# A two-layer graph network on one Trainium2 core: constants through one transfer and a spreading product, batch 1's statistics ahead of batch 0's second dots, the last product in parts

## The chip, the core and the metric

The kernel runs on one core of one Trainium2 chip. The metric is the device time of one execution in microseconds, as the median of several runs. A profiled execution gives a trace of every instruction. Engines are called as in the profile: PE (matrix products; PEld is its weight load), DVE (vector), ACT (scalar functions), POOL (GpSimd) and SP, which here only issues transfers.

## The reference, cut to what matters

There are B = 8 batches. Each has a feature matrix x (1024 x 128) and an adjacency matrix adj (1024 x 1024) of zeros and ones.

```python
h = maximum(_layernorm(x), 0.0)
x = x + _L0_gnn_ref(h, adj, W0, a, bias_a, bias_W)      # attention layer
h = maximum(_layernorm(x), 0.0)
x = x + _L1_gnn_ref(h, adj, W1, bias, prelu_a)          # graph layer, PReLU

# _L0_gnn_ref
XW = X @ W ; s_j = XW . a[:f] ; s_i = XW . a[f:]
den = exp(s_i[:, :, None] + s_j[:, None, :] + bias_a)
num = A @ den ; att = where(num != 0, den / num, 0) ; H = A @ (att @ XW) + bias_W

# _L1_gnn_ref
graph_o = adj @ (clip @ W.T) + bias
return where(graph_o >= 0, graph_o, prelu_a * graph_o)
```

The exponential of a sum is a product, so the attention layer splits: with E_i = exp(s_i) as a vector, num is (A E_i) times a row factor. The kernel never forms the 1024 x 1024 attention matrix.

## The kernel before, in words

A batch's 1024 rows lie as 8 rows for each of 128 partitions, in tiles of 128 x 8 x 128. Each batch b goes through these steps (names of functions in `build`, with their lines):

- `stats1` (L353, DVE) takes the moments of x and the negated mean `nm1`; `variance1` (L222, POOL) takes the inverse root `rs1`; `relu_centred` (L554, ACT) writes `r1`, eight activations.
- `dots(b, 0)` and `dots(b, 1)` (L365, DVE) multiply `r1` with the projected attention vectors, which `set_up` (L697, PE) left in the bank `WA`. `row_exponents` (L373) and `column_exponents` (L378) follow on DVE, the exponentials on ACT, `e_parts` (L266) on POOL, and `column_weights` (L386, DVE) writes `w`.
- `row_sums` (L708, PE) is A times E_i into the bank `R`: 64 products of 3 columns over four chunks of adj. `column_sums` (L731) sums `r1` with the weights `w`, `turn_sum` (L740) transposes the sum by way of ACT (`copy_sum` L609, `keep_turned` L615, which writes `hs`), and `spread_projection` (L744) multiplies `hs` with W0 into `S`.
- `g_parts` (L390, DVE) divides, and calls its result g; the text writes g(b) for it. `weighted` (L721, PE) is A times g into `Q`; `add_attention` (L409, DVE) forms x1 from `Q`, `S` and `xb`, which is x plus bias_W (`add_bias` L273, POOL); `stats2` and `moments2` (L428) or `variance2` (L238) and `root2` (L259) prepare the second norm.
- `normalise` (L579) and `upper_part` (L588) on ACT write the normed h and its upper half `hi`; `lower_part` (L279, POOL) writes the rest, `lo`. `product` (L748, PE) is A times (hi + lo) into the two banks of `GT`, 32 matmuls of 512 columns each; `copy_product` (L593, ACT) copies them to `gt`.
- `project` (L779, PE) multiplies `gt` with W1 into `Y`; `negative` (L598, ACT), `scale_negative` (L450, DVE) and `add_positive` (L457, DVE) are the PReLU and the residual; `store` writes a batch out.

The engines run programs of their own, in the order in which their blocks call these functions, and meet at semaphores only. This order is written out by hand: the first three batches at the start of each block, then a loop over t from 3, in which PE does batch t's sums, batch t-1's product and batch t-2's projection, and then the last batch. Transfers on SP's queue go in the order of L192 to L207; one transfer of x is 512 KB, and a chunk of adj is 1 MB, with four chunks a batch. A ring of three batches of adj keeps SP from running further ahead. Between the chunks of batch 1, PE does products without a use (`keep_warm` L704).

In the last batch `last_parts` (L39) cuts the output in three: rows 0 to 3 of each partition, 4 to 5 and 6 to 7. The product of the last batch is made in two halves of columns (h = 0, 1), in the order of L837 to L843, and the parts are projected at L844 to L848 (`project_last` L770).

## Time and profile before

| | us |
|---|---|
| median of three timed runs | 150.33 |
| lowest and highest of them | 149.06 and 153.1 |
| the profiled execution's own time | 149.02 |
| its span, from the first to the last instruction | 146.9 |
| PE busy | 122.7 |
| DVE busy | 116.9 |
| POOL busy | 87.7 |
| ACT busy | 80.8 |

The span leaves out 2.1 us that the execution has around its instructions. The busy times overlap, and they are sums over the whole span; what a stage waits for is read from the rows of that stage. All times of instructions in this document are counted from the start of the span.

### The profile page before, as it was taken

The page shows a single profiled execution, that of the slowest core. Times are in us where ns is not written, and L with a number is a line of the kernel's source. Part 1 is how long each engine was busy: PE and PEld are TensorE (multiplying, and loading weights), DVE is VectorE, ACT ScalarE, POOL GpSimd, SP SyncE. Part 2 cuts the span into 40 slices and gives each one's busy share as a digit, 9 for nine tenths or more (in the row PEclk, how much of TensorE's full clock was granted, in tenths as well). Part 3 has the DMA queues.
Part 4 walks back from the last instruction along what each step waited for, and adds up shares of the span by engine and source line. Part 5 has one row for each costly group of instructions (what it writes and reads, how often), then busy time and mean ns, then how long its engine had stood idle before and what let it go on. Part 6 is the DMA issues. An engine that isn't in the chain of part 4 may idle for free.

```text
span 146.9 us, 4452 instructions
## 1 busy us (share of the span) xinstructions
PE 122.7 (84%) x1592; PEld 79.8 (54%) x1605; DVE 116.9 (80%) x620; ACT 80.8 (55%) x215; POOL 87.7 (60%) x165
## 2 busy tenths in 40 slices
PE   0307289996998999499999999999999999999960
PEld 0205273555387547394488448844974596437450
DVE  2478588999986999869968999899989738982643
ACT  4241600698637814892189529934992467493350
POOL 0251577796787579977766978787878506440000
PEclk9999999999699999659999999999999999999997
...
GB/s 136 420 434 426 272 426 409 427 417 428 402 261 422 419 243 252 417 424 203 0 297 365 429 349 351 370 424 178 366 400 423 74 143 145 2 0 143 32 110 143
DMA packets 7652, 42.54 MB, mean 290 GB/s; under 512 B 848, under 2 KB 1488, under 8 KB 3536
## 3 DMA queue, kind: packets, MB, share of 16 engines
...
q8 instruction: 12, 0.20, 0.5%
q14 instruction: 8, 0.07, 0.1%
...
## 4 chain that ended last, share of the span: by engine, by line
PE 63%; DVE 17%; DMA 10%; issue 3%; ACT 2%; SPq 2%; DVEq 0%; ACTq 0%
PE GT L759 33%; DMA weights_sb<-weights 10%; PE Y L784 10%; PE Q L727 9%; PE R L716 6%; DVE st_sb L360 3%; DVE x_sb L418 3%; PE S L746 2%; DVE st_sb L425 2%; DVE px_sb L454 2%; PE S L736 2%; DVE out_sb L462 2%; ACT r_sb L559 1%; SPq L184 1%; DVE prod_sb L369 1%
## 5 line engine op out<-in xcount | busy, mean ns | idle before, releaser
L759 PE MATMUL GT<-adj_sb,hi_sb 128*128 128x512 bf16 x128 | 35.5, 403 | 0.0
L759 PE MATMUL GT<-adj_sb,lo_sb 128*128 128x512 bf16 x128 | 33.9, 387 | 0.0
L369 DVE SCALAR_TENSOR_TENSOR prod_sb<-r_sb,WA 128x128 f32<-128x128 f32 x128 | 28.0, 281 | 3.9 <-ACT r_sb L559 3.8
L584 ACT ACTIVATE h_sb<-x_sb,nb_sb,rs_sb 128x128 f32<-128x128 f32 x64 | 26.2, 481 | 4.5 <-POOL nb_sb L264 4.5
L282 POOL TENSOR_TENSOR lo_sb<-h_sb,hi_sb 128x512 f16<-128x512 f32 x14 | 16.2, 1159 | 12.6 <-ACT hi_sb L591 12.1
L559 ACT ACTIVATE r_sb<-x_sb,nm_sb 128x128 f32<-128x128 f32 x64 | 19.5, 388 | 6.6 <-DVE nm_sb L363 6.1
L276 POOL TENSOR_TENSOR xb_sb<-x_sb,rows_sb 128x512 f32<-128x512 f32 x16 | 20.4, 1280 | 2.3 <-DVE g_sb L407 1.8
L759 PEld LDWEIGHTS GT<-adj_sb,hi_sb 128*128 128x128 f16 x128 | 12.7, 100 | 16.0 <-issue 2.1
L759 PEld LDWEIGHTS GT<-adj_sb,lo_sb 128*128 128x128 f16 x128 | 12.2, 97 | 16.5 <-issue 0.5
L716 PE MATMUL R<-e_sb,adj_sb 128*128 128x3 bf16 x512 | 15.2, 165 | 5.7 <-POOL e_sb L271 5.0
L716 PEld LDWEIGHTS R<-e_sb,adj_sb 128*128 128x128 bf16 x512 | 14.5, 98 | 8.7 <-issue 7.6
L418 DVE SCALAR_TENSOR_TENSOR x_sb<-S,q_sb,xb_sb 128x128 f32<-128x128 f32 x64 | 17.9, 342 | 0.5 <-PE S L746 0.2
L784 PE MATMUL Y<-weights_sb,gt_sb 128*128 128x128 f32 x120 | 16.6, 284 | 1.1 <-issue 0.2
L784 PEld LDWEIGHTS Y<-weights_sb,gt_sb 128*128 128x128 f32 x120 | 16.5, 200 | 0.8
L596 ACT ACTIVATE gt_sb<-GT 128x512 f32<-128x512 f32 x16 | 9.6, 597 | 12.3 <-PE GT L759 12.3
L454 DVE SCALAR_TENSOR_TENSOR px_sb<-neg_sb,nal_sb,x_sb 128x512 f32<-128x512 f32 (+1 forms) x17 | 12.1, 713 | 5.0 <-ACT neg_sb L607 3.0
L727 PE MATMUL Q<-g_sb,adj_sb 128*128 128x3 bf16 x512 | 14.4, 165 | 1.3 <-DVE g_sb L407 1.3
L360 DVE BATCH_NORM_STATS2 st_sb<-x_sb 128x6 f32<-128x128 f32 x64 | 13.1, 278 | 2.8 <-DMA x_sb<-x 2.8
L727 PEld LDWEIGHTS Q<-g_sb,adj_sb 128*128 128x128 bf16 x512 | 14.3, 99 | 1.9 <-DVE g_sb L407 1.8
L577 ACT ACTIVATE ej_sb<-s_sb 128x8 f32<-128x8 f32 x8 | 1.7, 209 | 23.3 <-DVE s_sb L384 23.3
L425 DVE BATCH_NORM_STATS2 st_sb<-x_sb 128x6 f32<-128x128 f32 x64 | 14.0, 281 | 0.5
L236 POOL TENSOR_TENSOR rs_sb<-dv_sb,root_sb 128x8 f32<-128x8 f32 x8 | 13.1, 1641 | 0.6
...
## 6 DMA issues: line engine op xcount, KB each, us to landing
...
out<-out_sb SPq DMA_DIRECT2D x2, 128.0 KB, 1.9
rows_sb<-rows SPq DMA_DIRECT2D x1, 128.5 KB, 13.9
weights_sb<-weights SPq DMA_DIRECT2D x1, 128.0 KB, 14.7
```

The source lines that it names most:

```text
L276: tt(xb_sb[b % RING][:, half(h), :], x_sb[b % X_RING][:, half(h), :], bw_sb.unsqueeze(1).broadcast_to((P, HT, F)), ALU.add).then_inc(xb_re ...
L282: tt(lo_sb[s][:, half(h), :], h2_sb[:, half(h), :], hi_sb[s][:, half(h), :], ALU.subtract).then_inc(lo_pool, 1)
L360: ins = nc.vector.bn_stats(st[:, u, :], x_sb[b % X_RING][:, u, :])
L369: ins = stt(prod_sb[:, u, :], r1_sb[b % X_RING][:, u, :], ROOT / 2.0, WA[:, i, :], ALU.mult, ALU.mult, accum_out=dots_sb[:, i, u:u + 1])
L418: ins = stt(x1_sb[b % X1_RING][:, u, :], S[:, 0:F], q_sb[:, u:u + 1], xb_sb[b % RING][:, u, :], ALU.mult, ALU.add)
L425: ins = nc.vector.bn_stats(st2_sb[b % RING][:, u, :], x1_sb[b % X1_RING][:, u, :])
L559: ins = run(r1_sb[s][:, u, :], x_sb[b % X_RING][:, u, :], ACT.Relu, scale=2.0, bias=nm1_sb[s][:, u:u + 1])
L584: ins = run(h2_sb[:, u, :], x1_sb[b % X1_RING][:, u, :], ACT.Relu, scale=rs2_sb[s][:, u:u + 1], bias=nb2_sb[s][:, u:u + 1])
L716: ins = mm(R[:, 4 * u:4 * u + PARTS], adj_hi[s][:, u, c, :], e3_hi[b % RING][:, c, :], start=(c == 0), stop=(c == T - 1))
L727: ins = mm(Q[:, 4 * u:4 * u + PARTS], adj_hi[s][:, u, c, :], g3_hi[b % RING][:, c, :], start=(c == 0), stop=(c == T - 1))
L759: ins = mm(GT[:, h, :], (hi_sb, lo_sb)[part][b % RING][:, c, :], adj_hi[b % ADJ_RING][:, HT * h:HT * (h + 1), c, :], start=(c == 0 and par ...
L784: ins = mm(Y[:, h, F * u:F * (u + 1)], gt_sb[:, P * (HT * h + u):P * (HT * h + u + 1)], w1t_sb, start=False, stop=(u == HT - 1))
```

## The change

Four places change.

1. Constants. Before, three transfers brought them: `proj` (69 KB, ACT's queue), `rows` (two biases and the slope, spread to 128 partitions by the transfer, 128.5 KB, SP's queue) and `weights` (128 KB, SP's queue). Now `weights` (128 x 394 numbers, 197 KB) holds all matrices and comes on ACT's queue, and `row` is one row of 257 numbers. PE spreads the row by a product with a row of ones into `GT`, and ACT copies it to `rows_sb`.
2. The start. On DVE `stats1(1)` goes ahead of `dots(0, 1)`, and `column_exponents(1)` ahead of `add_attention(0, 0)`. On ACT `relu_centred(1)` goes ahead of `column_exponentials(0)`. On POOL the four `add_bias` calls of batches 0 and 1 move up. PE does 4 products fewer of `keep_warm`.
3. Batches 0 and 3. `negative(0, 0)` and `scale_negative(0, 0)` move up; `stats1(4)` goes ahead of `finish(0, 1)`; and in the turn t = 3 alone ACT does `keep_turned(3)` ahead of `relu_centred(4)`.
4. The end. The last product's first half of columns is finished before its second half is begun. The second half is made in three parts (2, 1 and 1 blocks of 128 columns) in banks of their own, each copied and projected by itself.

The core of the diff:

```diff
-    last_parts = (slice(0, HT), slice(HT, HT + HT // 2), slice(HT + HT // 2, T))
+    last_parts = (slice(0, HT), slice(HT, T - 2), slice(T - 2, T - 1), slice(T - 1, T))
...
+        gt_last = (GT[:, 0, :], GT[:, 1, :], Q, S)
+        y_last = (Y[:, 0, :], Y[:, 1, :], R, WA[:].rearrange("p i f -> p (i f)"))
...
-            sp.dma_start(rows_sb[:], rows.broadcast_to((P, 2 * F + 1))).then_inc(rows_in, 16)
-            sp.dma_start(weights_sb[:], weights).then_inc(weights_in, 16)
...
             variance1(0)
             e_parts(0)
+            pool.wait_ge(rows_ready, 1)
+            add_bias(0, 0)
             variance1(1)
+            add_bias(0, 1)
             e_parts(1)
-            pool.wait_ge(rows_in, 16)
             pool.wait_ge(g_ready, 1)
-            add_bias(0, 0)
-            add_bias(0, 1)
+            add_bias(1, 0)
+            add_bias(1, 1)
             set_up_bias()
             root2(0, 0)
-            add_bias(1, 0)
             root2(0, 1)
             lower_part(0, 0)
             variance1(2)
-            add_bias(1, 1)
             lower_part(0, 1)
...
             row_exponents(0)
+            stats1(1)
             dots(0, 1)
             column_exponents(0)
             column_weights(0)
-            stats1(1)
             dots(1, 0)
             row_exponents(1)
             g_parts(0)
             dots(1, 1)
+            column_exponents(1)
             add_attention(0, 0)
             stats2(0, 0)
             moments2(0, 0)
-            column_exponents(1)
             column_weights(1)
...
             dots(3, 0)
+            scale_negative(0, 0, half(0))
             attend(2)
             row_exponents(3)
             dots(3, 1)
             column_exponents(3)
-            scale_negative(0, 0, half(0))
+            add_positive(0, 0, half(0), y[:, half(0), :])
             column_weights(3)
-            add_positive(0, 0, half(0), y[:, half(0), :])
+            stats1(4)
             finish(0, 1)
-            stats1(4)
...
-            act.dma_start(proj_sb[:], proj).then_inc(proj_in, 16)
+            act.dma_start(weights_sb[:], weights).then_inc(weights_in, 16)
+            act.dma_start(row_sb[:], rows).then_inc(row_in, 16)
...
             relu_centred(0)
+            act.wait_ge(rows_done, 1)
+            run(rows_sb[:], GT[:, 0, 0:2 * F + 1], ACT.Copy).then_inc(rows_ready, 1)
             row_exponentials(0)
+            relu_centred(1)
             column_exponentials(0)
             copy_sum(0)
             keep_turned(0)
-            relu_centred(1)
...
             for t in range(3, B):
+                if t == 3:
+                    keep_turned(t)
                 at(relu_centred, t + 1)
-                keep_turned(t)
+                if t > 3:
+                    keep_turned(t)
...
-            copy_product(b, 0)
-            copy_product(b, 1)
-            for i, part in enumerate(last_parts):
-                negative_last(i, part)
+            copy_last(0)
+            negative_last(0, last_parts[0])
+            copy_last(1)
+            copy_last(2)
+            negative_last(1, last_parts[1])
+            copy_last(3)
+            negative_last(2, last_parts[2])
+            negative_last(3, last_parts[3])
...
+                mm(GT[:, 0, 0:2 * F + 1], one_sb[:], row_sb[:], start=True, stop=True).then_inc(rows_done, 1)
...
+            def product_last(i, blocks):
+                b, t = B - 1, last_parts[i]
+                for c in blocks:
+                    for part in range(2):
+                        ins = mm(of_last(gt_last, i), (hi_sb, lo_sb)[part][b % RING][:, c, :], adj_hi[b % ADJ_RING][:, t, c, :],
+                                 start=(c == 0 and part == 0), stop=(c == T - 1 and part == 1))
...
             row_sums(1, range(0, 1))
+            keep_warm(2)
+            row_sums(1, range(1, 2))
             keep_warm(5)
-            row_sums(1, range(1, 2))
-            keep_warm(6)
             row_sums(1, range(2, 3))
...
             product(b, 0, range(0, HT))
-            product(b, 1, range(0, HT))
             project(b - 1, 0)
             project(b - 1, 1)
             product(b, 0, range(HT, T))
-            product(b, 1, range(HT, T))
...
+            for i in range(1, len(last_parts)):
+                product_last(i, range(0, HT))
             project(b, 0)
-            pe.wait_ge(gt_ready, 2 * b + 2)
-            since(pe, out_ready, 2 * b)
-            project_last(1, Y[:, 1, :])
-            project_last(2, R)
+            product_last(1, range(HT, T))
+            product_last(2, range(HT, T))
+            pe.wait_ge(out_ready, 2 * b)
+            project_last(1)
+            product_last(3, range(HT, T))
+            project_last(2)
+            project_last(3)
```

How the instructions stand on two engines (lines are those of the kernel that the rows are of).

DVE at the start, before: from the first dots of batch 0 (`r1_sb0`) to the first step of g(0) on `R`.

```order
L369 SCALAR_TENSOR_TENSOR prod_sb,dots_sb<-r1_sb0,WA 128x128 x8
L376 TENSOR_TENSOR s_sb<-dots_sb,rs1_sb0 128x8
L369 SCALAR_TENSOR_TENSOR prod_sb,dots_sb<-r1_sb0,WA 128x128 x8
L380 TENSOR_TENSOR sj_sb<-dots_sb,rs1_sb0 128x8
L384 TENSOR_TENSOR s_sb<-sj_sb,proj_sb 128x8
L388 SCALAR_TENSOR_TENSOR w_sb0<-ej_sb,rs1_sb0 128x8
L360 BN_STATS st1_sb1<-x_sb1 128x6 x8
L363 SCALAR_TENSOR_TENSOR nm1_sb1<-st1_sb1 128x8
L369 SCALAR_TENSOR_TENSOR prod_sb,dots_sb<-r1_sb1,WA 128x128 x8
L376 TENSOR_TENSOR s_sb<-dots_sb,rs1_sb1 128x8
L395 TENSOR_REDUCE gv_sb<-R 128x8
```

The same stretch after the change.

```order
L376 SCALAR_TENSOR_TENSOR prod_sb,dots_sb<-r1_sb0,WA 128x128 x8
L383 TENSOR_TENSOR s_sb<-dots_sb,rs1_sb0 128x8
L367 BN_STATS st1_sb1<-x_sb1 128x6 x8
L370 SCALAR_TENSOR_TENSOR nm1_sb1<-st1_sb1 128x8
L376 SCALAR_TENSOR_TENSOR prod_sb,dots_sb<-r1_sb0,WA 128x128 x8
L387 TENSOR_TENSOR sj_sb<-dots_sb,rs1_sb0 128x8
L391 TENSOR_TENSOR s_sb<-sj_sb,weights_sb 128x8
L395 SCALAR_TENSOR_TENSOR w_sb0<-ej_sb,rs1_sb0 128x8
L376 SCALAR_TENSOR_TENSOR prod_sb,dots_sb<-r1_sb1,WA 128x128 x8
L383 TENSOR_TENSOR s_sb<-dots_sb,rs1_sb1 128x8
L402 TENSOR_REDUCE gv_sb<-R 128x8
```

The statistics and `nm1_sb1` of batch 1 moved ahead of batch 0's second dots; `w_sb0` is now behind them.

ACT at the turn t = 3, before: `hr_sb` and `hs_sb` are batch 3's, `r1_sb1` is batch 4's, `x1_sb2` batch 2's.

```order
L596 ACTIVATE gt_sb<-GT 128x512 x2
L612 ACTIVATE hr_sb<-S 128x128
L559 ACTIVATE r1_sb1<-x_sb1,nm1_sb1 128x128 x8
L617 ACTIVATE hs_sb<-S 128x1
L584 ACTIVATE h2_sb<-x1_sb2,nb2_sb0,rs2_sb0 128x128 x4
```

After the change.

```order
L601 ACTIVATE gt_sb<-GT 128x512 x2
L623 ACTIVATE hr_sb<-S 128x128
L628 ACTIVATE hs_sb<-S 128x1
L565 ACTIVATE r1_sb1<-x_sb1,nm1_sb1 128x128 x8
L589 ACTIVATE h2_sb<-x1_sb2,nb2_sb0,rs2_sb0 128x128 x4
L596 ACTIVATE hi_sb0<-h2_sb 128x512
```

The eight activations of `r1_sb1` went behind `hs_sb`.

ACT at the end, before: `gt_sb` are the last batch's copies of the product, the last three `neg_sb` its parts.

```order
L601 ACTIVATE neg_sb<-Y 128x512 x2
L596 ACTIVATE gt_sb<-GT 128x512 x2
L607 ACTIVATE neg_sb<-Y 128x512
L607 ACTIVATE neg_sb<-Y 128x256
L607 ACTIVATE neg_sb<-R 128x256
```

After the change.

```order
L612 ACTIVATE neg_sb<-Y 128x512 x2
L607 ACTIVATE gt_sb<-GT 128x512
L618 ACTIVATE neg_sb<-Y 128x512
L607 ACTIVATE gt_sb<-GT 128x256
L607 ACTIVATE gt_sb<-Q 128x128
L618 ACTIVATE neg_sb<-Y 128x256
L607 ACTIVATE gt_sb<-S 128x128
L618 ACTIVATE neg_sb<-R 128x128
L618 ACTIVATE neg_sb<-WA 128x128
```

Copies of parts (from `GT`, `Q` and `S`) now alternate with the negatives of parts (from `Y`, `R` and `WA`).

## Rows read from the trace of the kernel before

**Rows 1.** Page, part 4: shares of the span in the chain that ended last.

```profile
PE GT L759 33%; DMA weights_sb<-weights 10%; PE Y L784 10%; PE Q L727 9%; PE R L716 6%; DVE st_sb L360 3%; DVE x_sb L418 3%; PE S L746 2%; DVE st_sb L425 2%; DVE px_sb L454 2%; PE S L736 2%; DVE out_sb L462 2%; ACT r_sb L559 1%; SPq L184 1%; DVE prod_sb L369 1%
```

**Rows 2.** Busy time by stretch: from:to, length, engines (instructions), PEclk, DMA share, GB/s.

```profile
36.00:38.00 2.00, 2.00 (x20) 0.87 (x17) 1.83 (x10) 1.67 (x7) 1.14 (x3) 0.51 1.01 422
...
60.00:62.00 2.00, 0.25 (x1) 0.25 (x2) 1.63 (x13) 2.00 (x9) 1.92 (x3) 0.50 1.02 422
...
80.00:100.00 20.00, 19.82 (x227) 12.10 (x228) 19.08 (x108) 12.24 (x34) 16.57 (x34) 1.00 0.98 388
```

**Rows 3.** Timeline of the start: start, length, engine, line, operation, [idle before <-releaser].

```profile
10.71 0.20 POOL L271 TENSOR_TENSOR e_sb<-e_sb 128x8 f32<-128x8 f32 x1
...
12.45 0.17 DVE L388 SCALAR_TENSOR_TENSOR w_sb<-ej_sb,rs_sb 128x8 f32<-128x8 f32 x1 [0.28 <-ACT ej_sb L577]
12.53 1.64 DVE L360 BATCH_NORM_STATS2 st_sb<-x_sb 128x6 f32<-128x128 f32 x8
...
12.67 1.08 PE L736 MATMUL S<-r_sb,w_sb 128*32 128x128 f32 x16 [0.67 <-DVE w_sb L388]
...
14.60 0.57 PE L716 MATMUL R<-e_sb,adj_sb 128*128 128x3 bf16 x16
...
14.84 2.43 ACT L559 ACTIVATE r_sb<-x_sb,nm_sb 128x128 f32<-128x128 f32 x8
...
18.41 0.17 DVE L395 TENSOR_REDUCE gv_sb<-R 128x8 f32<-128x24 f32 x1
...
18.94 0.80 PE L746 MATMUL S<-weights_sb,hs_sb 128*128 128x128 f32 x2 [2.52 <-DMA weights_sb<-weights]
...
19.47 0.17 DVE L407 TENSOR_TENSOR g_sb<-g_sb 128x8 f32<-128x8 f32 x1
```

**Rows 4.** Issues of the first 30 us: KB each, us from issue to landing.

```profile
weights_sb<-weights SPq DMA_DIRECT2D x1, 128.0 KB, 14.7
```

**Rows 5.** Timeline around g(1), DVE, POOL and PE.

```profile
29.33 1.16 POOL L282 TENSOR_TENSOR lo_sb<-h_sb,hi_sb 128x512 f16<-128x512 f32 x1
...
29.59 0.93 DVE L363 SCALAR_TENSOR_TENSOR nm_sb<-st_sb 128x8 f32<-128x8 f32 x1
...
30.45 0.21 POOL L227 TENSOR_TENSOR dv_sb<-st_sb 128x8 f32<-128x8 f32 x1
...
33.23 1.26 POOL L276 TENSOR_TENSOR xb_sb<-x_sb,rows_sb 128x512 f32<-128x512 f32 x1
33.26 1.26 DVE L407 TENSOR_TENSOR g_sb<-g_sb 128x8 f32<-128x8 f32 x1
...
34.58 1.79 PE L727 MATMUL Q<-g_sb,adj_sb 128*128 128x3 bf16 x64 [1.34 <-DVE g_sb L407]
```

**Rows 6.** Timeline of the turn t = 3, and of DVE at g(4).

```profile
58.57 1.05 PE L784 MATMUL Y<-weights_sb,gt_sb 128*128 128x128 f32 x8
...
59.20 2.44 ACT L559 ACTIVATE r_sb<-x_sb,nm_sb 128x128 f32<-128x128 f32 x8 [2.30 <-DVE nm_sb L363]
...
60.26 0.17 DVE L407 TENSOR_TENSOR g_sb<-g_sb 128x8 f32<-128x8 f32 x1
...
61.75 0.79 PE L746 MATMUL S<-weights_sb,hs_sb 128*128 128x128 f32 x2 [2.13 <-ACT hs_sb L617]
...
76.16 0.18 DVE L395 TENSOR_REDUCE gv_sb<-R 128x8 f32<-128x24 f32 x1 [1.17 <-PE R L716]
```

**Rows 7.** The chain that ended last, in order of time: start, length, what.

```profile
41.51 1.72 PE R L716 x64
...
64.47 1.91 PE Y L784 x8
...
130.21 3.56 PE GT L759 x15
...
135.98 3.61 PE GT L759 x16
...
144.12 0.42 DVE out_sb L462
```

More of the change, by code:

```diff
@@ L26, in since, with build @@
         eng.wait_ge(signal, count)
-def build(nc, x, adj, proj, rows, weights, out):
+def build(nc, x, adj, weights, rows, out):
     B, N, F = x.shape
@@ L113, in build @@
         hs_sb = sb("hs_sb", [P, 1])
-        proj_sb = sb("proj_sb", [P, F + 2 + T])
-        w0t_sb, a_sb, ba_sb = proj_sb[:, 0:F], proj_sb[:, F:F + 2], proj_sb[:, F + 2:F + 2 + T]
+        weights_sb = sb("weights_sb", [P, 3 * F + 2 + T])
+        w0t_sb, w0_sb, w1t_sb = (weights_sb[:, F * i:F * (i + 1)] for i in range(3))
+        a_sb, ba_sb = weights_sb[:, 3 * F:3 * F + 2], weights_sb[:, 3 * F + 2:3 * F + 2 + T]
+        row_sb = sb("row_sb", [1, 2 * F + 1])
+        one_sb = sb("one_sb", [1, P])
         rows_sb = sb("rows_sb", [P, 2 * F + 1])
         bw_sb, b1_sb, al_sb = rows_sb[:, 0:F], rows_sb[:, F:2 * F], rows_sb[:, 2 * F:2 * F + 1]
-        weights_sb = sb("weights_sb", [P, 2 * F])
-        w0_sb, w1t_sb = weights_sb[:, 0:F], weights_sb[:, F:2 * F]
         b1r_sb = sb("b1r_sb", [P, 2, F])
@@ L169, in build, with of_last @@
         q_done, gt_done, y_done = sem("q_done"), sem("gt_done"), sem("y_done")
+        gt_last = (GT[:, 0, :], GT[:, 1, :], Q, S)
+        y_last = (Y[:, 0, :], Y[:, 1, :], R, WA[:].rearrange("p i f -> p (i f)"))
+        def of_last(banks, i):
+            t = last_parts[i]
+            return banks[i][:, 0:F * (t.stop - t.start)]
         block = ctx.enter_context(nc.Block())
@@ L545, in _ @@
                 scale_negative(t, i, part)
-                add_positive(t, i, part, y[:, part, :] if i < 2 else r_last)
+                add_positive(t, i, part, of_last(y_last, i).rearrange("p (u f) -> p u f", f=F))
         @block.scalar
@@ L596, in copy_product, with copy_last @@
                 run(gt_sb[:, 512 * h:512 * (h + 1)], GT[:, h, :], ACT.Copy, scale=ROOT / H_SCALE).then_inc(gt_ready, 1)
+            def copy_last(i):
+                b, t = B - 1, last_parts[i]
+                act.wait_ge(gt_done, 2 * b + i + 1)
+                act.wait_ge(y_done, 2 * b)
+                run(gt_sb[:, P * t.start:P * t.stop], of_last(gt_last, i), ACT.Copy, scale=ROOT / H_SCALE).then_inc(gt_ready, 1)
             def negative(b, h):
@@ L606, in negative_last @@
                 since(act, px_ready, 2 * (b - 1) + (2 if i else 1))
-                run(neg_sb[:, t, :], y[:, t, :] if i < 2 else r_last, ACT.Relu, scale=-1.0).then_inc(neg_ready, 1)
+                run(neg_sb[:, t, :], of_last(y_last, i).rearrange("p (u f) -> p u f", f=F), ACT.Relu, scale=-1.0).then_inc(neg_ready, 1)
             def copy_sum(b):
@@ L646, in _ @@
             column_exponentials(2)
+            negative(0, 0)
             copy_sum(2)
-            negative(0, 0)
             keep_turned(2)
@@ L685, in _ @@
             negative(b - 1, 1)
-            copy_product(b, 0)
-            copy_product(b, 1)
-            for i, part in enumerate(last_parts):
-                negative_last(i, part)
+            copy_last(0)
[6 more added lines that the diff above has]
+            negative_last(3, last_parts[3])
             for s in range(RING):
-                act.wait_ge(out_stored[s], 16 * (len(range(s, B, RING)) + (2 if s == (B - 1) % RING else 0)))
+                act.wait_ge(out_stored[s], 16 * (len(range(s, B, RING)) + (len(last_parts) - 1 if s == (B - 1) % RING else 0)))
         @block.tensor
```

35 lines of the change are left out of this document (20 added, 15 removed).

## The prediction

> **What bounds the kernel now.** I read the chain of waits first: it runs through PE's products, and a tenth of the span is one transfer, `weights_sb` [rows 1]. Then the busy time by stretch. From 80 to 100 us PE is busy 19.82 of 20 us and DVE 19.08, at full clock [rows 2]. So the loop is bound by PE with DVE close behind it, and nothing in the loop from t = 4 on is edited. Whatever the change gives or takes must come from three places outside it: the start up to g(1), the turn t = 3, and the end. In the same view two stretches show a granted clock near 0.5, which is 1.2 GHz and not 2.4: 36 to 38 us and 60 to 62 us [rows 2]. Ahead of each PE stood idle, 1.34 us for g(1) [rows 5] and 2.13 us for `hs` of batch 3 [rows 6]. Last I read the timeline of each place, for what ends its waits.
>
> **The start: constants.** The matrix transfer landed 14.7 us after its issue [rows 4], and PE's spreading product waited 2.52 us for it, until 18.94 [rows 3]. But g(0) was ready only at 19.47 + 0.17 = 19.64, and that product ends at 19.74. The 10% of the chain thus hides a chain almost as long through DVE: removing the transfer alone gives 0.1 us. In exchange 197 KB instead of 69 KB travel beside the first x. At 422 GB/s [rows 2] the 128 KB more are 0.3 us, between 0 (if x is served first) and 0.3 us on everything that hangs on x. I take 0.15. The spreading of `row` (a product and one ACT copy, after `relu_centred(0)`) lies in time in which both engines wait, and costs nothing on the path.
>
> **The start: g(0).** The first end to look at is `w(0)`, not g(0), since PE has `column_sums(0)` and `turn_sum(0)` queued ahead of the second half of `row_sums(0)`. Before, w(0) came at 12.45, the column sums at 12.67 and the third chunk at 14.60 [rows 3]. Now ACT does `relu_centred(1)` (2.43 us) before the exponential that w(0) needs. Step by step: `e_parts(0)` ends on POOL at 10.91 [rows 3], where `add_bias(0, 0)` now starts, until 12.2. DVE's statistics of x(1) would let nm(1) run at 11.7. But a small DVE operation that falls into a big POOL operation ends with it: nm(2) started at 29.59 and took 0.93 us, to the end of `lower_part` at 30.49; g(1)'s last step started at 33.26, behind `add_bias` at 33.23, and took 1.26 us instead of 0.17 [rows 5]. So nm(1) ends at 12.2. `relu_centred(1)` then ends at 14.7, the exponential at 14.9 (0.21), w(0) starts at 14.85 to 14.9, 2.4 us later than before. Column sums to third chunk took 1.93 us, and two chunks take 0.57 each [rows 3]: R is complete at 18.1, and g(0), which DVE is now free to begin at once, starts 0.3 us before its old 18.41. With 0.15 for x the gain left is 0.15 us. What was meant to be an earlier g(0) is eaten by a later w(0).
>
> **From g(0) to g(1).** `column_exponents(1)` now runs at 21.2, and POOL then does the two `add_bias(1, .)` (2 x 1.26 us from g(0) on, to 22.1). Its operations read two tensors in SBUF, as nm(2) did. I expect them held until 22.1, so x1(0, 0) comes 0.8 us late. In return w(1) and x1(0, 1) come without waiting for the exponential; at nm(2) some 0.2 us of delay remains. The collision at g(1) repeats itself: POOL's `variance1(2)` starts where nm(2) is released, at 30.45, and its next operation came 2.78 us later, at 33.23; DVE's last step of g(1) came 2.81 us after the same point [rows 5]. Both stay, only that POOL's operation is now `lower_part` (1.16 us) and no longer `add_bias` (1.26 us). So g(1) gains 0.1 and loses 0.2. Four `keep_warm` products fewer take nothing from the path, since PE still waits for g(1). Sum of the start: -0.15 + 0.1 = 0 to the nearest tenth, between -1.2 us (neither lock is met and g(1) is free) and +1.3 us.
>
> The Trainium skill, "SBUF — State Buffer", section "SBUF: two separate sides", says that the port pair of VectorE and GpSimd is an exclusive lock: an operation of VectorE with two SBUF inputs and one of GpSimd that reads SBUF go one after the other, first come first served. By that rule, the trace agrees: nm(2) paid 0.76 us and the last step of g(1) 1.09 us over a usual 0.17. Without the rule, g(0) would start 0.5 us earlier still and the total would be 144.8 and not 145.3.
>
> **The turn t = 3.** `spread_projection(3)` waited until 61.75 for `hs`, since ACT did eight activations (2.44 us from 59.20) ahead of `keep_turned(3)` [rows 6]. With that order turned, `hs` comes soon after PE's `project(1, 0)`, which ends at 59.62. What is late next is g(3), on DVE: ready at 60.43 before [rows 6]. `stats1(4)` has moved ahead of `finish(0, 1)`, so nm(4) is not in the way, but px and out of `finish(0, 1)` are, and the two `add_bias(3, .)` of POOL (2.5 us) can hold g(3)'s small steps. I take 60.6. `weighted(3)` then starts at 60.6 instead of 61.75 + 0.79 = 62.54: -1.9 us. PE's idle time shrinks from 2.13 us to about 0.6, so I expect no fall of the clock: `project(1, 1)` takes 1.05 us and not 1.91 [rows 6, 7], and the issue gap of 0.24 ahead of it goes: -1.1. ACT gets to `normalise(2, 0)` 0.5 us earlier (hs at 58.6, r1(4) to 61.1), so `hi` of batch 2 is there at 63.4, as PE is. DVE is the cover that may fail: at g(4) it was ready 1.17 us ahead of PE [rows 6], and `row_exponents(4)` can be held by `add_bias(4, 0)`. I give back 0.3. Sum -2.7, between -1.2 (DVE late by a lock at g(3) or ahead of `attend(3)`) and -3.1. `scale_negative(0, 0)` (0.75 us) moves into DVE's wait for Q(2) and frees 0.7 us of DVE later, ahead of w(3), which PE takes only behind the 32 products of batch 1: no gain by itself.
>
> **The end.** In the old order, 8 of the 16 products that run from 130.21 on [rows 7] belong to batch 7's second half of columns and stand ahead of its first half. Now they come behind: `project(7, 0)` can run 8 products earlier. 16 products take 3.61 us [rows 7], so 1.8 us. Its ACT and DVE work (0.6 + 0.75 + 0.69 us) starts 1.8 us earlier. What is late next are the parts. PE has 3 x 16 narrower products in place of 16. By columns alone they cost the same 3.6 us; by number, at the 27 ns of a 3-column product (1.72 us for 64, [rows 7]), no less than 1.3 us and, at 226 ns each, no more than 10.8. The nearest is the price by columns plus a little each; I take 3.9. The last part then leaves PE at about 142.1, ACT's negative ends at 142.4, px and out of 128 columns (some 0.25 each) at 143.3. Before, the last out ended at 144.54 [rows 7], held by DVE's chain of six operations. That is -1.2; one more transfer to issue on SP (0.33 to 0.4 us) does not stand last. I take -1.1, between -1.6 and +0.5.
>
> The Trainium skill, "TensorE: Matmul & The Clock Gate", section "Back-to-back issue gap", gives N / 2.4 + 2.5 ns from one warm matmul to the next; by that the 48 products would cost 3.5 us and the end -1.3. The trace shows 226 ns at 512 columns, 10 ns above it.
>
> **Sum.** 149.02 (the profiled execution) + 0 - 2.7 - 1.1 = 145.2 or, with the unrounded start, 145.3. The median of the runs shown is 1.3 us above the profiled execution and the lowest 0.04, so I forecast 145.6 for a median. 2% of 149 is 3.0 us, about what a measurement of this kernel tells from no change.
>
> **The rivals.**
> - A: w(0) is locked out. w(0) starts 2.65 to 2.7 us after nm(1) is released. POOL's `add_bias(0, 1)` starts 2.78 us after it, by the same distance as in [rows 5]. The two are 0.1 us apart. If POOL is first, w(0) ends with `add_bias`, 1.1 us later, and column sums, R and g(0) with it: 146.7. For it: the same race was lost by 0.03 us at 33.26. Against: the computed order.
> - B: the turn t = 3 gives half. A lock holds g(3), or `row_exponents(4)`, for a whole `add_bias`, PE idles over 1 us again and the clock falls again: -1.2 instead of -2.7, 147.1.
> - C: the first fall of the clock goes too. From 36.37 to 41.51 us [rows 5, 7] 16 products took 5.14 us; at full clock they take 3.6. If g(1) is not locked, PE's idle time shrinks by 1.1 us and this stretch may stay at 2.4 GHz: 145.6 - 1.5 = 144.1.
> - D, the slow side: fewer `keep_warm` products leave PE less busy ahead of batch 0's product, and it runs at 1.2 GHz from 29 us on, through both halves and into batch 1's. A product costs 0.43 instead of 0.226 us; with 32 of them slow beyond those that are slow already, the loss is 6.5 us: 152.1, which is slower by 2%. It decides from about 31 such products. Against it: PE still works from 19 us on with few gaps, and the clock came back after both falls.
>
> **How the numbers follow.** Forecast 0.48 (its own range 144.6 to 146.6), A 0.17, B 0.16, C 0.13, D 0.06. Leaving D and the far end of C out gives 143.7 to 148.2. Faster by over 2%: most of the forecast (0.40), all of C, 0.07 of A and B: 0.60. Slower by over 2%: D, 0.06. Within 2%: the rest, 0.34.
>
> **What would show it.** Right: w(0) near 14.9 us, g(0) done near 19.5, g(1)'s last step over 1 us long, no idle PE over 1 us and clock 1.00 around 60 us, the last out some 1.2 us nearer to `negative` of the first part. Wrong: g(0) done before 19 us or after 20.5, a granted clock near 0.5 after 58 us, or turns from t = 4 on longer than 14.1 us (PE's steps at 76.16 and at the turns behind it), which would make DVE the bound.

## The result: about 1% faster, less than half of what was forecast

The changed kernel takes 148.79 us as a median of 20 executions (146.3 to 151.91), the kernel before, on the same chip, 150.06 (148.29 to 154.92): 0.85% less. The ratio is 0.9875 with a 95% interval of 0.9835 to 0.9915. Here and below medians are over all executions, while ratios leave out the slow ones, those over 1.5% above the fastest of their kernel, which are 13 of the changed kernel's 20. The forecast was 145.6, with a range of 143.7 to 148.2, so the median lies above the range. The profiled execution took 147.84 us (span 145.5); the sum of the prediction for it was 145.3. So 2.5 us are to be found.

How the two profiles stand against each other, in starts of `weighted` (bank Q) and of other marks, us:

| mark | before | changed | gain so far |
|---|---|---|---|
| Q of batch 0 | 19.7 | 19.5 | 0.2 |
| Q of batch 1 | 34.6 | 35.3 | -0.7 |
| Q of batch 3 | 62.3 | 60.8 | 1.5 |
| Q of batch 4 | 77.8 | 75.8 | 2.0 |
| Q of batch 5 | 91.93 | 91.56 | 0.4 |
| Q of batch 7 | 119.8 | 119.6 | 0.2 |
| end of the last out | 144.54 | 143.45 | 1.1 |

The chain that ended last no longer has the transfer of [rows 1]:

```profile
PE GT L783 34%; PE Y L818 8%; PE Q L751 7%; PE R L740 7%; ACT r_sb L565 5%; DVE prod_sb L376 4%; PE S L760 4%; DVE st_sb L367 3%; DVE x_sb L425 3%; DMA x_sb<-x 3%; PE Y L815 2%; DVE st_sb L432 2%; DVE out_sb L469 2%; PE GT L730 2%; DVE px_sb L461 1%
```

**The start.** The timeline of the changed kernel's DVE, POOL and PE, against [rows 3] (start, length, engine, line, operation, idle before):

```profile
11.12 1.28 POOL L283 TENSOR_TENSOR xb_sb<-x_sb,rows_sb 128x512 f32<-128x512 f32 x1
...
15.16 1.27 POOL L283 TENSOR_TENSOR xb_sb<-x_sb,rows_sb 128x512 f32<-128x512 f32 x1
```

```profile
11.95 0.48 DVE L370 SCALAR_TENSOR_TENSOR nm_sb<-st_sb 128x8 f32<-128x8 f32 x1
...
15.04 0.17 DVE L395 SCALAR_TENSOR_TENSOR w_sb<-ej_sb,rs_sb 128x8 f32<-128x8 f32 x1 [0.55 <-ACT ej_sb L582]
...
18.22 0.18 DVE L402 TENSOR_REDUCE gv_sb<-R 128x8 f32<-128x24 f32 x1 [1.08 <-PE R L740]
...
21.15 0.94 DVE L387 TENSOR_TENSOR sj_sb<-dots_sb,rs_sb 128x8 f32<-128x8 f32 x1
```

nm(1) stayed until `add_bias(0, 0)` ended at 12.40; w(0) came at 15.04, 0.12 us ahead of `add_bias(0, 1)`. The race of rival A was won by that much, and in all the later profiles with this order w(0) stands at 14.9 to 15.0 too. g(0) is done at 19.45, in spite of a w(0) that comes 2.6 us later.

**From g(0) to g(1)** stands what the prediction missed. PE, changed kernel:

```profile
22.94 2.29 PE L730 MATMUL GT<-adj_sb,ones_sb 128*128 128x512 bf16 x5
25.08 0.56 PE L740 MATMUL R<-e_sb,adj_sb 128*128 128x3 bf16 x16
26.48 1.08 PE L760 MATMUL S<-r_sb,w_sb 128*32 128x128 f32 x16 [0.84 <-DVE x_sb L425]
27.50 2.31 PE L730 MATMUL GT<-adj_sb,ones_sb 128*128 128x512 bf16 x5
29.61 2.34 PE L783 MATMUL GT<-adj_sb,hi_sb 128*128 128x512 bf16 x8
...
32.83 0.55 PE L740 MATMUL R<-e_sb,adj_sb 128*128 128x3 bf16 x16
...
35.30 1.78 PE L751 MATMUL Q<-g_sb,adj_sb 128*128 128x3 bf16 x64 [0.78 <-DVE g_sb L414]
```

```profile
33.41 0.18 DVE L402 TENSOR_REDUCE gv_sb<-R 128x8 f32<-128x24 f32 x1 [1.16 <-PE R L740]
33.63 0.77 DVE L405 SCALAR_TENSOR_TENSOR gv_sb<-gv_sb 128x8 f32<-128x8 f32 x1
...
35.07 0.17 DVE L414 TENSOR_TENSOR g_sb<-g_sb 128x8 f32<-128x8 f32 x1
```

In this stretch PE starts at half pace in both kernels: the five products of 512 columns from 22.94 on take 2.14 us to the start of what follows, 0.43 us each, and before the five from 21.94 on 2.10 us. Before, PE had its full pace by 26.98, where `column_sums(1)` took 0.64 us. In the changed kernel, with four `keep_warm` products fewer, PE runs dry at 25.6, waits 0.84 us, and is still at half pace behind the wait: `column_sums(1)` takes 1.08 us, and the next five products take 2.11 us (27.50 to 29.61) where 5 x 0.226 = 1.13 would do. R of batch 1 is complete 1.3 us later than before (its last chunk starts at 32.83, before at 31.55), and DVE waits 1.16 us for it before g(1). Part of this comes back: a POOL operation held one step of g(1) in both kernels, the last one before (1.26 us), and here only the rest of it falls on the second step (0.77 us). So Q of batch 1 is 0.7 us late. The granted clock stands at 1.00 in this stretch; the pace shows only in the lengths.

**The turn t = 3**, against [rows 6]:

```profile
56.83 0.19 DVE L370 SCALAR_TENSOR_TENSOR nm_sb<-st_sb 128x8 f32<-128x8 f32 x1
56.94 1.83 DVE L461 SCALAR_TENSOR_TENSOR px_sb<-neg_sb,nal_sb,x_sb 128x512 f32<-128x512 f32 x1
...
60.62 0.17 DVE L414 TENSOR_TENSOR g_sb<-g_sb 128x8 f32<-128x8 f32 x1
62.80 1.20 DVE L383 TENSOR_TENSOR s_sb<-dots_sb,rs_sb 128x8 f32<-128x8 f32 x1
```

```profile
59.23 0.17 ACT L628 ACTIVATE hs_sb<-S 128x1 f32<-128x1 f32 x1 [1.63 <-PE S L766]
59.30 2.45 ACT L565 ACTIVATE r_sb<-x_sb,nm_sb 128x128 f32<-128x128 f32 x8
```

```profile
60.84 1.78 PE L751 MATMUL Q<-g_sb,adj_sb 128*128 128x3 bf16 x64 [0.30 <-DVE g_sb L414]
...
62.70 1.05 PE L818 MATMUL Y<-weights_sb,gt_sb 128*128 128x128 f32 x8
64.09 1.97 PE L783 MATMUL GT<-adj_sb,hi_sb 128*128 128x512 bf16 x8 [0.34 <-ACT hi_sb L596]
```

The last three starts were at 62.34, 64.47 and 66.18 before. `hs` is there at 59.4; what ends PE's wait is g(3), as forecast, at 60.79 (forecast 60.6, and with the 0.7 us of the start 61.3). nm(4), which ACT awaited until 59.20 before, now comes at 57.02.

**Then the clock.** Busy time by stretch (length, PE, PEld, DVE, ACT, POOL, PEclk, DMA share, GB/s), and PE there:

```profile
60.00:62.00 2.00, 1.70 (x50) 1.51 (x50) 1.74 (x16) 2.00 (x7) 1.75 (x6) 1.00 1.02 426
62.00:78.00 16.00, 15.41 (x227) 10.24 (x224) 15.42 (x82) 12.00 (x33) 13.85 (x24) 1.00 0.81 312
78.00:80.00 2.00, 2.00 (x10) 1.31 (x9) 1.93 (x7) 2.00 (x7) 1.86 (x2) 0.54 1.04 428
```

```profile
75.84 1.77 PE L751 MATMUL Q<-g_sb,adj_sb 128*128 128x3 bf16 x64
77.47 0.38 PE L815 MATMUL Y<-b1p_sb,ones_sb 128*128 128x512 bf16 x1
77.69 1.46 PE L818 MATMUL Y<-weights_sb,gt_sb 128*128 128x128 f32 x8
78.94 3.23 PE L783 MATMUL GT<-adj_sb,hi_sb 128*128 128x512 bf16 x8
```

The fall of 60 to 66.6 us is gone, and another has come at 78.2, where the kernel before had none: eight products take 3.2 us instead of 1.97, and 1.6 of the 2.0 us gained are lost by Q of batch 5.

**The end**, against [rows 7]: PE's narrow products and DVE's last steps.

```profile
135.59 0.27 PE L798 MATMUL GT<-adj_sb,hi_sb 128*128 128x256 bf16 x1
...
136.50 0.22 PE L798 MATMUL Q<-adj_sb,hi_sb 128*128 128x128 bf16 x1
...
136.96 0.22 PE L798 MATMUL S<-adj_sb,hi_sb 128*128 128x128 bf16 x1
...
137.43 0.38 PE L815 MATMUL Y<-b1p_sb,ones_sb 128*128 128x512 bf16 x1
```

```profile
139.36 0.75 DVE L461 SCALAR_TENSOR_TENSOR px_sb<-neg_sb,nal_sb,x_sb 128x512 f32<-128x512 f32 x1 [2.99 <-ACT neg_sb L618]
...
143.16 0.29 DVE L469 SCALAR_TENSOR_TENSOR out_sb<-WA,px_sb 128x128 f32<-128x128 f32 x1
```

8 products of 256 columns take 0.91 us and 16 of 128 columns 0.93 (135.59, 136.50, 137.43): 1.84 for a half, 3.7 for both, as by columns alone; 3.9 was taken. From the start of Q of batch 7 to the end of the last out it is 24.71 us before and 23.85 now: 0.9 us.

### The profile page after: what moved, and what is told of

Its sections match the earlier page's. It is cut to its first block, busy times and chain, and to the rows that moved or that the text cites. A ratio compares the mean times of both kernels' runs of the same rounds, so it can differ in the third digit from the quotient of the medians.

```text
span 145.5 us, 4538 instructions
## 1 busy us (share of the span) xinstructions
PE 126.1 (87%) x1636; PEld 81.5 (56%) x1636; DVE 119.7 (82%) x623; ACT 81.8 (56%) x219; POOL 88.0 (60%) x165
## 4 chain that ended last, share of the span: by engine, by line
PE 67%; DVE 20%; ACT 6%; DMA 3%; issue 2%; DVEq 0%
PE GT L783 34%; PE Y L818 8%; PE Q L751 7%; PE R L740 7%; ACT r_sb L565 5%; DVE prod_sb L376 4%; PE S L760 4%; DVE st_sb L367 3%; DVE x_sb L425 3%; DMA x_sb<-x 3%; PE Y L815 2%; DVE st_sb L432 2%; DVE out_sb L469 2%; PE GT L730 2%; DVE px_sb L461 1%
## 5 line engine op out<-in xcount | busy, mean ns | idle before, releaser
L783 PE MATMUL GT<-adj_sb,hi_sb 128*128 128x512 bf16 x120 | 33.7, 417 | 0.3 <-ACT hi_sb L596 0.3
L783 PE MATMUL GT<-adj_sb,lo_sb 128*128 128x512 bf16 x120 | 31.1, 389 | 0.0
L783 PEld LDWEIGHTS GT<-adj_sb,hi_sb 128*128 128x128 f16 x120 | 12.1, 102 | 16.7 <-issue 4.4
L783 PEld LDWEIGHTS GT<-adj_sb,lo_sb 128*128 128x128 f16 x120 | 11.6, 97 | 15.7 <-issue 0.8
L740 PE MATMUL R<-e_sb,adj_sb 128*128 128x3 bf16 x512 | 14.9, 165 | 3.9 <-POOL e_sb L278 3.9
L461 DVE SCALAR_TENSOR_TENSOR px_sb<-neg_sb,nal_sb,x_sb 128x512 f32<-128x512 f32 (+2 forms) x18 | 13.4, 746 | 3.7 <-ACT neg_sb L618 3.5
L818 PEld LDWEIGHTS Y<-weights_sb,gt_sb 128*128 128x128 f32 x120 | 16.0, 194 | 0.6
L601 ACT ACTIVATE gt_sb<-GT 128x512 f32<-128x512 f32 x14 | 8.4, 598 | 8.8 <-PE GT L783 8.8
```

Source lines behind the costliest of these rows:

```text
L740: ins = mm(R[:, 4 * u:4 * u + PARTS], adj_hi[s][:, u, c, :], e3_hi[b % RING][:, c, :], start=(c == 0), stop=(c == T - 1))
L783: ins = mm(GT[:, h, :], (hi_sb, lo_sb)[part][b % RING][:, c, :], adj_hi[b % ADJ_RING][:, HT * h:HT * (h + 1), c, :], start=(c == 0 and par ...
L818: ins = mm(Y[:, h, F * u:F * (u + 1)], gt_sb[:, P * (HT * h + u):P * (HT * h + u + 1)], w1t_sb, start=False, stop=(u == HT - 1))
```

## The experiments

The theory after the result: the misses are (1) the `keep_warm` products, 0.7 us, and (2) a fall of TensorE's clock that moved and did not go; the gain at t = 3 comes from the order of `stats1(4)`. The rivals: the early `hs` brings the gain; the old start was better; the end brings less than it seems; the new fall is made by the new order. There are twelve runs in three lots, each lot on a chip of its own with the kernel before beside it (medians 149.32, 150.11 and 150.52): the four runs from e1 to e4, the four from a1 to e6, and the last four. Places and distances within a run are of its one profiled execution.

**e1_end_alone**: before, with the new constants and the new end. All orders of the start and of batches 0 and 3 go back:

```diff
-            keep_warm(2)
-            row_sums(1, range(1, 2))
             keep_warm(5)
+            row_sums(1, range(1, 2))
+            keep_warm(6)
...
-                if t == 3:
-                    keep_turned(t)
                 at(relu_centred, t + 1)
-                if t > 3:
-                    keep_turned(t)
+                keep_turned(t)
```

> The changed kernel with the start, batch 0's early negative and the turn t = 3 in the order of before: only the constants and the end are new. Theory 1 (the end gives what was worked out, 1.1 us, and the constants nothing): ratio to before 0.992 to 0.994, last output of DVE ending 1.0 to 1.2 us earlier against the start of batch 6's product than before, and w(0) near 12.6 us. Rival (PE's narrower products cost more than their columns, and the saving of the changed kernel comes from elsewhere): ratio 0.998 or more.

149.36 us, ratio 0.9982 (0.9945 to 1.002), where the rival had its ratio. The last out ends 23.84 us behind Q of batch 7 (120.6), as in the changed kernel and 0.9 less than before, so the rival's reason is not borne out. But that Q comes 0.8 us later than before, of which 0.2 to 0.3 stand at Q of batches 0 and 1 already and the rest comes from batch 4 on. The 0.9 us of the end are read from profiles; no time of a whole execution shows them.

**e2_no_hs**: the changed kernel, `keep_turned(3)` back behind the eight activations (the second half of the diff above).

> The changed kernel with keep_turned(3) behind relu_centred(4) again. Theory 1 (the early hs takes 2 us off the way to batch 4's weighted product, and a later fall of the clock, at 78 us, gives 1.6 us of it back): PE idle for over 1.5 us near 60 us with a fall of the clock there, none at 78 us, and a ratio to before of about 0.992, only 0.4 us worse than the changed kernel (0.9875). Rival (the early hs brings its 2 us to the end, and the fall at 78 us belongs to something else): ratio near 1.0, 2 us worse than the changed kernel.

146.98 us, ratio 0.9849 (0.9813 to 0.9886): the early `hs` brings nothing. Neither the idle time over 1.5 us nor the fall near 60 us that was expected is there. ACT at the turn t = 3 in this kernel:

```profile
56.37 2.44 ACT L565 ACTIVATE r_sb<-x_sb,nm_sb 128x128 f32<-128x128 f32 x8
58.71 0.15 ACT L628 ACTIVATE hs_sb<-S 128x1 f32<-128x1 f32 x1
58.76 1.64 ACT L589 ACTIVATE h_sb<-x_sb,nb_sb,rs_sb 128x128 f32<-128x128 f32 x4
```

With `stats1(4)` ahead of `finish(0, 1)` the mean of batch 4 is there at 55.9, ACT begins at once and is through with the eight activations before `hs` could be computed. The product of batch 2 starts 27.95 us behind Q of batch 1 (62.53 - 34.58), in the changed kernel 28.79 (64.09 - 35.30). Of these 0.8 us 0.4 stand ahead of Q of batch 2 already (10.56 against 10.96), where the first fall starts earlier, at 35.3 and not at 37.2. The other 0.4 belong to the early `hs`: from Q of batch 2 on it is 17.39 against 17.83, since in the changed kernel PE waits 0.34 us for `hi` behind the later activations. At Q of batch 4 they are gone: 29.55 against 29.58, as PE here waits 0.56 us for batch 4's `hs`. So the early `hs` neither gives nor costs anything in the end.

This kernel has the changed kernel's `keep_warm` too, and yet PE is at full pace behind the same wait, and Q of batch 1 starts at 34.58:

```profile
26.41 0.64 PE L757 MATMUL S<-r_sb,w_sb 128*32 128x128 f32 x16 [0.86 <-DVE x_sb L425]
26.98 1.30 PE L727 MATMUL GT<-adj_sb,ones_sb 128*128 128x512 bf16 x5
```

**e3_old_start**: the changed kernel with the old orders of the start on DVE, ACT and POOL, and the old `keep_warm` (5, 6, 5).

> The changed kernel with the start of before (order of DVE, ACT and POOL in batches 0 and 1, and 5, 6, 5 products of keep_warm); the constants, the turn t = 3 and the end are new. Theory 1 (the new start costs 0.7 us): weighted(1) starts near 34.6 us and not at 35.3, ratio to before 0.982 to 0.985. Rival (the start is made up for later, since DVE is ahead there): ratio as the changed kernel, 0.987 to 0.989.

147.61 us, ratio 0.9892 (0.9829 to 0.9954). Q of batch 0 at 19.9, of batch 1 at 36.1 and not at 34.6 as expected (PE waits 2.08 us for g(1), since two steps of g(1) are held, 1.16 and 1.07 us, and not one), of batch 3 at 62.7. The old start is not better: with the same `keep_warm`, Q of batch 1 stands at 34.8, 34.9 and 36.1 with it (g2, e1, e3) and at 34.7, 34.5 and 34.7 with the new one (e4, b1, b2), and the interval of the total includes the changed kernel's ratio.

**e4_warm_back**: the changed kernel with the old `keep_warm` alone (the first half of the diff above).

> The changed kernel with 5, 6 and 5 products of keep_warm instead of 2, 5 and 5. Theory 1 (with four products fewer PE goes over to its full pace some 4 us later, at 30.4 us and not at 26, and this is why the second half of row_sums(1) is late): the products of hi at 29 us follow each other every 0.23 us from the first on, g(1)'s first step starts 0.5 to 1.2 us before 33.4, and weighted(1) before 34.9. Rival (PE is late at g(1) because column_sums(1) waits for x1(0, 1) until 26.5 us and five products of keep_warm stand behind it): weighted(1) stays at 35.2 or later.

147.01 us, ratio 0.9842 (0.9811 to 0.9872). PE does not run dry ahead of `column_sums(1)`, and the pace holds:

```profile
26.83 0.64 PE L760 MATMUL S<-r_sb,w_sb 128*32 128x128 f32 x16
27.40 1.31 PE L730 MATMUL GT<-adj_sb,ones_sb 128*128 128x512 bf16 x5
29.01 1.98 PE L783 MATMUL GT<-adj_sb,hi_sb 128*128 128x512 bf16 x8 [0.30 <-ACT hi_sb L596]
...
34.66 1.79 PE L751 MATMUL Q<-g_sb,adj_sb 128*128 128x3 bf16 x64 [1.10 <-DVE g_sb L414]
```

Q of batch 1 starts at 34.66 instead of 35.30, which is the missing 0.7 us. The price is that of the late full pace. That the four products missing from `keep_warm` are its cause is likely and not certain. With 2, 5 and 5 of them `column_sums(1)` took 1.08 us in five of seven profiles (changed, a1, a2, f1, g1) and 0.64 in two, e2 and e6, whose Q of batch 1 starts at 34.6 and 34.5. With 5, 6 and 5 it took 0.64 to 0.75 in all seven. The time of the whole does not part the two: e2 has 146.98 us and e4 147.01.

**a1_again** and **a2_again**: the changed kernel twice more, unedited, one execution each.

> The changed kernel once more, unedited, for the place of the clock's falls. If the second fall (at 78 to 82 us in the first profile of it) is set by the order of the instructions, it comes again at the product of the turn t = 4, between 76 and 82 us. If it is set by something outside the kernel's order, it lies at another turn or is missing, and the time then moves by the 1.5 us that one fall costs. The starts of the products (Q of batch 3 at 60.8, R of batch 4 at 72.0) should repeat to 0.2 us under either theory, since they come before it.

> The same kernel a third time, for the same question: with the order as the cause, the falls lie where they lay in both earlier profiles; with another cause, three profiles show at least two places for the second one.

147.84 and 149.18 us. The order of instructions does not fix the place of the falls. The first begins at 36 to 37 us in all three profiles; the second at 78.2, at 64.0 and at 63.4 us, and a2_again has a third at 94.1. Busy time by stretch, a2_again:

```profile
64.00:66.00 2.00, 2.00 (x6) 0.68 (x5) 1.97 (x9) 2.00 (x7) 1.90 (x2) 0.50 1.00 422
94.00:97.00 3.00, 2.78 (x7) 1.00 (x8) 2.96 (x17) 1.57 (x4) 2.75 (x6) 0.53 1.04 434
78.00:81.00 3.00, 3.00 (x28) 1.95 (x25) 2.64 (x12) 3.00 (x9) 2.47 (x3) 1.00 1.03 426
```

Where both fell alike they repeat to 0.5 us (Q of batch 3 at 60.8, 60.6, 60.3). The mean clock of an execution counts the falls: 0.977 with two, 0.960 with three. Of the first 20 executions of the changed kernel 7 had 0.960, 9 had 0.976 or more; of the kernel before 43 of the 56 executions of the three lots have 0.958 to 0.962, in the profile shown one fall at 36 and one of double length at 60. So the profile of the changed kernel is one of its better draws.

**f1_filled_wait**: six products without a use in PE's wait for g(1).

```diff
+            def fill_wait(n):
+                for i in range(n):
+                    mm(Y[:, i % 2, :], ones_sb[:], adj_hi[0][:, 0:HT, i % T, :], start=True, stop=True)
...
             spread_projection(1)
+            fill_wait(6)
             weighted(1)
```

> The changed kernel with six products without a use in PE's wait for g(1), ahead of `weighted(1)` (512 columns each, 0.23 us at full clock, 1.4 us in all, about as long as the wait). If PE's idle time of over 1 us before `weighted(1)` is what makes the clock fall near 37 us, the fall goes or comes later and the time is up to 1.5 us less than the changed kernel's. If the fall comes from something else that stands before it (the gaps of the whole start), it stays at 37 to 41 us and the time is the same within 0.3 us, or 0.3 us more if the last of the six ends behind g(1).

147.14 us (146.93 to 147.46, four executions, each with a clock of 0.988, one fall), ratio 0.9812 (0.9746 to 0.9879). The fall at 37 us is gone; one comes at 47.

**e6_old_end**: the changed kernel with the old end (its `last_parts` of three, and the orders of ACT and PE in the last batch as before).

```diff
-    last_parts = (slice(0, HT), slice(HT, T - 2), slice(T - 2, T - 1), slice(T - 1, T))
+    last_parts = (slice(0, HT), slice(HT, HT + HT // 2), slice(HT + HT // 2, T))
...
+            product(b, 1, range(0, HT))
             project(b - 1, 0)
             project(b - 1, 1)
             product(b, 0, range(HT, T))
-            for i in range(1, len(last_parts)):
-                product_last(i, range(0, HT))
+            product(b, 1, range(HT, T))
```

> The changed kernel with the end of before: one product in two halves of columns, three parts, and the first four products of each half ahead of batch 6's projection. If the new end is worth 0.9 to 1.1 us, as in the comparison of the two traces and in the run of the end alone, the last out stands 0.9 to 1.1 us later behind the start of batch 7's Q than in the changed kernel (24.7 to 24.9 us instead of 23.85), and the ratio to before is 0.994 or more instead of 0.9875. If part of that is bought back by the projection of batch 6 ahead of the product (PE idles less there), it is under 0.5 us.

149.72 us as a median of ten executions (146.51 to 150.79). Its profile, of 147.43 us, has the last out 24.71 us behind Q of batch 7 (118.14 to 142.85): 0.9 us, as expected. The time of the whole says nothing on 0.9 us here, since the ten executions have from one to four falls.

**g1_hs_without_stats**: the changed kernel with the early `hs`, and with the old order of `stats1(4)` and of batch 0's PReLU.

```diff
-            scale_negative(0, 0, half(0))
             attend(2)
...
-            add_positive(0, 0, half(0), y[:, half(0), :])
+            scale_negative(0, 0, half(0))
             column_weights(3)
-            stats1(4)
+            add_positive(0, 0, half(0), y[:, half(0), :])
             finish(0, 1)
+            stats1(4)
```

> The changed kernel with the old order of `negative(0, 0)`, `scale_negative(0, 0)`, `add_positive(0, 0)` and `stats1(4)`, and still with batch 3's `hs` ahead of the eight activations of batch 4. If the early `hs` is what brings the gain at t = 3, Q of batch 3 starts 25.5 us behind Q of batch 1, as in the changed kernel, and the ratio stays at 0.9875. If the gain comes from `stats1(4)` and early `hs` alone only swaps places, ACT waits for batch 4's mean as before (until 59.2) and does `normalise(2, 0)` late: Q of batch 3 may still come early, but batch 2's product then waits about 2 us for its `hi`, and its distance from Q(1) is 30.5 us or more (changed 28.8, before 31.6).

149.42 us, ratio 0.9951 (0.9898 to 1.0003); the profiled execution, with 151.3 us, is the longest of the ten. The forecast of the rival failed in its sizes: PE gets `hs` at 58.1 and starts Q of batch 3 at 59.94, 24.8 us behind Q of batch 1, and the product of batch 2 at 63.45, 28.3 behind, less than in the changed kernel. But there was no fall at 37 us in this profile, and in the others that fall lies between the two marks. From Q of batch 2 on, which stands behind it, the profiles can be compared (us):

| profile | early `hs` | `stats1(4)` early | Q(2) to product of batch 2 | Q(2) to Q(4) | falls in it |
|---|---|---|---|---|---|
| before | no | no | 20.61 | 32.25 | one, of double length |
| g1 | yes | no | 18.44 | 30.81 | one, and the start of another |
| e2 | no | yes | 17.39 | 29.55 | none |
| changed | yes | yes | 17.83 | 29.58 | none |
| a1 | yes | yes | 17.83 | 30.82 | one |

At Q of batch 4 it makes no difference which of the two edits is there, or both: with a fall in the stretch it is 30.8 us (g1, a1), without one 29.6 (e2, changed). They are alternatives and not a sum. Whether a fall lies in the stretch differs between executions of one kernel, as a1 and the changed kernel show.

**g2_constants_alone**: the kernel before with the new constants alone.

> The kernel before with nothing but the new constants: one transfer for all matrices, and the row spread by a product. If the transfer of `weights` was on the path, Q of batch 0 comes 0.1 us earlier than before (19.7). If another chain was as long (g(0) through DVE), it comes at 19.7 or, with 128 KB more beside the first x, at up to 20.0 (as with the end and the constants together, 19.9), and the time is that of before within 0.5 us. Ratio 0.998 to 1.003.

149.81 us, ratio 1.0007 (0.9967 to 1.0047). Q of batch 0 at 19.9: the 14.7 us transfer hid a chain as long, and 0.2 us are lost in the profile.

**b1_no_hs_warm** and **b2_filled**: the changed kernel without the early `hs` and with the old `keep_warm`, and the same with the six products of f1.

> The changed kernel without the early `hs` and with the old number of `keep_warm` products (5, 6, 5). If the two edits each cost the changed kernel something, Q of batch 1 starts at 34.6 in every run and Q of batch 3 25.2 us later, and the median is at or below 147.0 us, ratio 0.980 to 0.985. If the runs with either one undone were only lucky in the clock, the median is between 147.5 and 148.8.

> The kernel of b1_no_hs_warm with six products without a use in PE's wait for g(1). If filling the wait takes away one fall of the clock, as it seemed to in f1_filled_wait (clock 0.988 in four of four executions), the granted clock is 0.988 here too and the median 1.0 to 1.6 us below b1_no_hs_warm. If what f1_filled_wait showed was chance, the two have the same clock and time within 0.4 us. Q of batch 1 may be 0.2 us later, since the six products must end first.

b1: 146.15 us (145.88 to 149.4), ratio 0.9786 (0.9726 to 0.9845), the best of all and below both kernels, though its interval still touches the changed kernel's; its Q of batch 1 starts at 34.5. Its profile has falls at 37 and 47. b2: 148.54 us (147.21 to 151.24), ratio 0.9902 (0.986 to 0.9944), with clocks from 0.949 to 0.983. The two by stretch, first b2_filled, then b1_no_hs_warm:

```profile
36.00:38.00 2.00, 2.00 (x25) 1.05 (x23) 1.80 (x9) 1.57 (x7) 1.15 (x3) 1.00 1.00 414
38.00:40.00 2.00, 2.00 (x14) 0.86 (x12) 1.97 (x10) 1.62 (x5) 1.75 (x2) 1.00 0.61 240
47.00:50.00 3.00, 3.00 (x13) 1.53 (x12) 2.93 (x13) 2.69 (x7) 2.05 (x3) 0.53 1.01 415
```

```profile
36.00:38.00 2.00, 2.00 (x17) 0.82 (x15) 1.82 (x10) 1.62 (x7) 1.25 (x3) 0.73 0.96 397
38.00:40.00 2.00, 2.00 (x6) 0.70 (x5) 1.97 (x9) 0.93 (x4) 1.61 (x2) 0.50 0.63 250
47.00:50.00 3.00, 2.78 (x19) 2.62 (x17) 2.29 (x10) 2.94 (x7) 1.24 (x2) 0.52 1.02 423
```

The filled wait takes the fall at 37 us away again. But b2 falls at 47 and at 91, and over ten executions it is slower than b1. Whether f1 was the better for it by chance, or for a reason that holds only there, stays open; the expectation of 0.988 failed.

## Why the prediction was wrong

**The start.** Constants, nm(1), w(0), R and g(0) came within 0.25 us of the steps (g(0) at 19.45, before 19.64 and forecast 0.15 ahead of it), the operation of POOL that holds batch 1's column exponents (0.94 us) came too. A step that failed is "Four `keep_warm` products fewer take nothing from the path, since PE still waits for g(1)". It took PE's wait for g(1) to be slack. It is, but only up to R of batch 1, which PE itself must finish first: PE ran dry, came to its full pace late and finished R 1.3 us late, and g(1) with it, 0.7 us late. The price of the late pace is shown by e4. That fewer products cause it is borne out by five profiles of seven against none of seven, and two with the same few products (e2, e6) go without it. For the same reason g(1)'s last step took 0.17 us and not the over 1 us that was to show the prediction right. In e2, e4 and e6, where R was in time, POOL held one step of g(1) for 1.08 us, and Q of batch 1 came at 34.5 to 34.7, as forecast.

**The turn t = 3.** The size by Q of batch 4 was right in this profile: 77.8 - 2.7 + 0.7 = 75.8, measured 75.84. In a1 and a2, with a fall at 64, Q of batch 4 stands 1.2 us farther behind Q of batch 2, so luck has a part in it. (The sum took the old start of Q of batch 3 at 62.54; the trace has 62.34.) The reason was half wrong. The text gave the gain to the turned order of `hs`; e2 has the same gain without it, from `stats1(4)`, which the text named only as something that is "not in the way", and g1 has it from `hs` alone. `row_exponents(4)` was held for 1.20 us, as allowed for.

**The clock.** This is the step that cost most. The text's "so I expect no fall of the clock" was right for 60 us and wrong as a saving of 1.1 us for the whole: the changed kernel falls at 78, or at 64, or at 63 and 94. The fall at 78 costs 1.6 us up to the next Q, that at 64 1.2 us. The sum took the falls for a fixed property of a place in the program, to be removed with the idle time ahead of them. This is most of the error: 0.7 (start) + 1.6 (fall) + 0.2 (end) = 2.5, against 147.84 - 145.3 = 2.5. (The terms as they stand give 145.2 and not 145.3.) For the median another 1.0 us comes in, since a third of the executions have a third fall; the text added 0.3.

**The rivals.** A did not happen, by 0.12 us. B had a fall at the turn t = 3, in a1 and a2, but not for its reason: no operation of POOL kept g(3) so long that PE idled over 1 us. C did not happen: the first fall stayed. D happened in small: with fewer `keep_warm` products PE was at half pace longer, but only to some 30.4 us (an estimate: about two of the eight products from 29.61 on are slow), and not through batch 0's product and on into batch 1's. The text had the mechanism there, at 6.5 us, while its own sum put it at nothing.

**The end** was mis-sized by 0.2: 0.9 us for 1.1. The new order of the halves gave the 1.8 us that were forecast for it: DVE begins the first part 19.76 us behind Q of batch 7 and not 21.54. What stands last is DVE's chain, as it was: from 141.34 on it works without a pause on three parts (0.90, 0.63 and 0.63 us of operations, to 143.45). The shorter product does not matter there.

The Trainium skill, "SBUF — State Buffer", section "SBUF: two separate sides", says that a VectorE operation with two inputs in SBUF and a GpSimd one that reads SBUF exclude each other, and that the first to start has the ports for the whole instruction. By that rule, the trace agrees at the start too: w(0), first by 0.12 us, took its usual 0.17.

**What stays open.** Why a turn between t = 3 and 7 falls in one execution and not in the next. Idle time of over 0.3 us is not its condition: a2_again fell at 64 behind waits of 0.29 and 0.35 us, where the profile shown of the same kernel, behind 0.30 and 0.34, held its clock, and f1 held it there behind 0.81. All falls seen from 35 us to the last batch begin in the stretch of a turn that holds the products of R and Q, or within 2 us behind it, and none in the middle of the 32 wide products; b1 has one more at 142.7, where PE has ended. Why PE comes to full pace at 26 us in some executions and at 30 in others is open too. The Trainium skill, "TensorE: Matmul & The Clock Gate", section "A second HAM failure mode: psum-queue depth-cycling", tells of a kernel that cycles through PSUM banks and in which PE's short idle moments between groups of products come often enough for the clock to swing. By that rule these short waits could be the cause; the runs here show them with a fall and without.
